# An attention, cross-attention and gated feed-forward block: head loops unrolled into periods, projections summed over heads in PSUM, split score blocks

**Trace summary.** The page is one execution under the profiler, slowest core; times in us unless marked ns, Lnnn a source line. Parts: engine busy times, 40 slices in busy tenths (PEclk is TensorE's granted clock), DMA queues, the critical chain, the costliest instruction groups (busy, mean ns, idle before and its releaser), DMA issues.

```text
span 339.2 us, 7039 instructions
## 1 busy us (share of the span) xinstructions
PE 320.8 (95%) x2048; PEld 287.2 (85%) x2048; DVE 292.0 (86%) x923; ACT 161.1 (47%) x496; POOL 164.5 (49%) x157
## 2 busy tenths in 40 slices
PE   5799799999999999999999999999999999999894
PEld 2579698999999999999999999999998878987772
DVE  0699999899989998999999989998999999978784
ACT  2486554555555555544444444444444335442351
POOL 0647756566656665654444444444446333413433
PEclk9999989999999999999999999999999999999999
DMA  6905202122211121011010110001101000000002
GB/s 209 407 23 154 81 13 64 62 65 63 62 62 62 62 62 62 31 34 31 31 34 31 33 34 32 31 31 31 31 31 33 0 3 0 1 33 3 0 14 79
DMA packets 9926, 17.98 MB, mean 53 GB/s; under 512 B 1200, under 2 KB 2224, under 8 KB 9776
## 3 DMA queue, kind: packets, MB, share of 16 engines
q1 hardware_dynamic: 9904, 17.71, 15.9%
HBM read 16.66 MB, written 1.05 MB: 52 GB/s over the span
## 4 chain that ended last, share of the span: by engine, by line
DVE 57%; issue 20%; ACT 10%; PE 6%; POOL 2%; DMA 2%; DVEq 1%; ACTq 1%; SPq 1%; POOLq 0%
DVE rope L671 12%; DVE rope L669 11%; DVE rope L670 7%; DVE head_lo L694 6%; ACT probs L929 5%; ACT probs L931 5%; DVE masked L679 3%; DMA stage<-w_qk_dram 2%; DVE stats L769 2%; DVE probs L689 2%; DVE acc L701 2%; DVE rinv L686 2%; DVE acc L779 2%; POOL rstd L1127 1%; DVE probs L688 1%
## 5 line engine op out<-in xcount | busy, mean ns | idle before, releaser
L1085 POOL TENSOR_TENSOR qk_lo<-stage,qk_hi 128x512 fp32r<-128x512 f32 x32 | 41.9, 1311 | 68.5 <-ACT qk_hi L911 68.5
L1092 POOL TENSOR_TENSOR qr<-rope 128x512 f32<-128x512 f32 x32 | 40.7, 1272 | 46.1 <-DVE rope L671 46.1
L929 ACT ACTIVATE probs<-masked,nmin 128x128 f32<-128x128 f32 x64 | 25.3, 395 | 69.2 <-DVE nmin L679 69.2
L1092 POOL TENSOR_TENSOR kr<-rope 128x512 f32<-128x512 f32 x32 | 41.3, 1292 | 25.5 <-DVE rope L671 25.5
L938 ACT ACTIVATE vals<-bank_vy 128x512 f32<-128x512 f32 x32 | 19.1, 596 | 55.0 <-PE bank_vy L344 54.7
L344 PE MATMUL bank_vy<-v_hi,x_hi 128*128 (+1 forms) x128 | 36.8, 288 | 0.8 <-DVE acc L701 0.7
L344 PE MATMUL bank_vy<-o_hi,head_hi 128*128 (+1 forms) x122 | 36.9, 302 | 0.0
L344 PE MATMUL bank_vy<-v_hi,x_lo 128*128 (+1 forms) x128 | 36.2, 282 | 0.0
L344 PE MATMUL bank_vy<-v_lo,x_hi 128*128 (+1 forms) x128 | 36.1, 282 | 0.0
L679 DVE CUSTOM_DVE_ANT_0 masked<-bank_s,mask 128x128 f32<-128x128 f32 (+1 forms) x128 | 34.1, 319 | 2.2 <-issue 1.0
L344 PE MATMUL bank_vy<-o_hi,head_lo 128*128 (+1 forms) x122 | 34.4, 282 | 0.0
(11 more groups left out here) (175 smaller groups left out, 967.2 us busy)
## 6 DMA issues: line engine op xcount, KB each, us to landing
stage<-w_qk_dram SPq DMA_DIRECT2D x32, 256.0 KB, 2.7
stage<-w_v_dram SPq DMA_DIRECT2D x8, 256.0 KB, 3.0
stage<-w_o_dram SPq DMA_DIRECT2D x8, 256.0 KB, 2.8
acc<-x_nat_dram SPq DMA_DIRECT2D x1, 1024.0 KB, 7.7
kr<-ctx_T_dram SPq DMA_DIRECT2D x2, 256.0 KB, 3.3
rope<-x_T_dram SPq DMA_DIRECT2D x1, 512.0 KB, 6.3
energy<-x_T_dram SPq DMA_DIRECT2D x1, 512.0 KB, 5.0
out_dram<-acc SPq DMA_DIRECT2D x2, 256.0 KB, 2.5
```

Source lines behind the costliest of these rows:

```text
L929: act.activation(probs[:, b, 0:S0], masked[:, b, 0:S0], ACT.Exp, bias=nmin[:, b, 0:1], scale=-1.0, accum_out=rsum[:, b, 0:1])
L1085: pool.tensor_tensor(weight_part(piece, it, slot, 1), staged(piece), weight_part(piece, it, slot, 0).bitcast(F32), ALU.subtract).then_inc( ...
L1092: pool.tensor_tensor(dst[:, slot % 2, :], rope[:, n, :], rope[:, n + 1, :], ALU.add).then_inc(rotated, 1)
```

**Starting point.**

- time before: 341.13 us, median of 3 runs (340.75 to 341.56)
- the profiled execution: 341.19 us, span 339.2 us
- TensorE (PE) busy: 320.8 us, 95% of the span, 2048 matmuls
- VectorE (DVE) busy: 292.0 us, 86%
- ScalarE (ACT) busy: 161.1 us, 47%
- GpSimd (POOL) busy: 164.5 us, 49%
- sum of the output projection into SBUF (`acc<-bank_vy,acc`): 30 times, 685 ns each
- residual added on TensorE in the tail (`bank<-acc,ident`): L416, 8 of the products with `bank_s`, 379 ns each

**Task.**

```python
q, k = _rope(q, k, offset=0)
valid = (j > i - WINDOW) & (j <= i)
scores = jnp.einsum('bhnd,bhkd->bhnk', q, k) * scale
scores = jnp.where(valid[None, None], scores, -jnp.inf)
att = jax.nn.softmax(scores, axis=-1)
out = jnp.einsum('bhnk,bhkd->bhnd', att, v)
y = jnp.einsum('bni,di->bnd', out, w_o)
...
x = _layernorm(x + _L0_attn_ref(x, L0_attn_w_qkv, L0_attn_w_o), axis=-1)
x = _layernorm(x + _L0_xattn_ref(x, ctx_1024, L0_xattn_Wq, L0_xattn_bq, L0_xattn_Wk, L0_xattn_bk), axis=-1)
x = _layernorm(x + _L0_ffn_ref(x, L0_ffn_weight, L0_ffn_gate_w, L0_ffn_A_w, L0_ffn_B_w), axis=-1)
```

**Patch.** The two loops are unrolled over 32 periods, so that every period can hold a piece of its own. The loads of tokens and of the first head's weights go ahead of the cross-attention's, and the cross-attention's scores and softmax move from the start into periods 5 to 14. The output projection of all heads sums in two PSUM banks of its own (`bank_y`); VectorE adds it to the tokens once for each group of tokens. The second score block is split into two of 64 queries by 128 keys, which write the two halves of the partitions. Scores of both sequences share one bank and so do their transposes; four transposes a head replace six; ScalarE copies the transposed probabilities in three parts. One reciprocal a step replaces two. The residual of the mixing and of the dense layer is put into the weights (a one on their diagonal). The side work of the first two sequences is dealt out, at most one piece a period, to periods 16 to 31.

```diff
+            sp.dma_start(x_first[:, 0, :], x_T[:, 0, 0:PAIR]).then_inc(xT_in[0], 16)
+            load_qk(0)
+            sp.dma_start(x_first[:, 1, :], x_T[:, 1, 0:PAIR]).then_inc(xT_in[1], 16)
             sp.dma_start(cosT[:, :], rope_cos).then_inc(tab_in, 16)
             sp.dma_start(sinT[:, :], rope_sin).then_inc(tab_in, 16)
+            sp.dma_start(cross_w[:, :], cross_wT).then_inc(ctx_in, 16)
+            sp.dma_start(ctx_sb, ctx_T).then_inc(ctx_in, 16)
+            load_qk(1)
+            load_v(0)
+            sp.dma_start(mask[:, :], score_mask).then_inc(mask_in, 16)
+            sp.dma_start(ident_pad[:, :], identity).then_inc(mask_in, 16)
+            load_qk(2)
+            sp.dma_start(x_second, x_T[:, :, PAIR:2 * PAIR]).then_inc(xT2_in, 16)
+            load_qk(3)
+            load_o(0)
...
+            load_qk(4)
+            load_v(1)
+            sp.wait_ge(xproj_ready, 4)
+            sp.dma_start(acc[:, :, :], x_nat).then_inc(nat_in, 16)
+            for p in range(1, UNITS - 4):
+                load_qk(p + 4)
+                if p % 2 and (p + 3) // 2 < GROUPS:
+                    load_v((p + 3) // 2)
+                if p % 2 == 0 and p // 2 < GROUPS:
+                    load_o(p // 2)
+            for part, done, count in ((B0, x3_done_act, 2), (B1, x3_done_act, 4), (T4, x3_done_act, 5),
+                                      (T5, x3_done_act, 6), (T6, x3_done, 1), (T7, x3_done, 2)):
...
+            def first_projections():
+                for k in range(KT):
+                    pe.wait_ge(hi_done[0], 1)
+                    pe.wait_ge(xhi_done, k + 1)
+                    for what, dst in enumerate((bank_q, bank_k)):
+                        pe.matmul(dst[:, :], qk_hi[:, 0, what, k, :], x_hi[:, k, tokens(0)],
+                                  start=(k == 0), stop=False)
+                for k in range(KT):
+                    pe.wait_ge(xlo_done, k + 1)
+                    for what, dst in enumerate((bank_q, bank_k)):
+                        pe.matmul(dst[:, :], qk_hi[:, 0, what, k, :], x_lo[:, k, tokens(0)], start=False, stop=False)
+                pe.wait_ge(lo_done[0], 1)
+                for what, (dst, ready) in enumerate(((bank_q, q_ready), (bank_k, k_ready))):
+                    for k in range(KT):
+                        mm = pe.matmul(dst[:, :], qk_lo[:, 0, what, k, :], x_hi[:, k, tokens(0)],
+                                       start=False, stop=(k == KT - 1))
+                    mm.then_inc(ready, 1)
...
+            def scores(u):
+                pe.wait_ge(q_rotated, u + 1)
+                pe.wait_ge(k_rotated, u + 1)
+                wait(pe, masked_done, 2 * u)
+                q, k = qr[:, u % 2, :], kr[:, u % 2, :]
                 for b in range(2):
                     o = b * SEQ
+                    pe.matmul(bank_s[:, o:o + S0], q[:, o:o + P], k[:, o:o + P], start=True, stop=True,
+                              skip_group_check=True)
                 for b in range(2):
+                    o = b * SEQ
+                    third, fourth = o + P, o + P + WINDOW
+                    near = k[:, o + WINDOW:o + P + WINDOW].rearrange("p (a n) -> p a n", a=2)[:, ::-1, :]
+                    pe.matmul(bank_s[0:WINDOW, o + S0:o + SW], q[:, third:fourth], near,
+                              start=True, stop=True, skip_group_check=True)
+                    mm = pe.matmul(bank_s[WINDOW:P, o + S0:o + SW], q[:, fourth:o + SEQ], k[:, third:o + SEQ],
+                                   start=True, stop=True, skip_group_check=True)
+                mm.then_inc(scores_ready, 1)
+            def transposes(u):
+                pe.wait_ge(probs_done, u + 1)
+                wait(pe, t_copied, u)
                 for b in range(2):
+                    p, o = probs[:, u % 2, b, :], b * SEQ
+                    pe.transpose(bank_t[:, o:o + P], p[:, S0:SW], ident)
+                    mm = pe.transpose(bank_t[:, o + P:o + SEQ], p[:, 0:S0], ident)
+                mm.then_inc(t_ready, 1)
+            def attend(u):
+                pair, j = u // 2 % 2, u % 2
+                wait(pe, head_done, u)
+                pe.wait_ge(v_copied, 2 * (u // 2) + 2)
+                pe.wait_ge(t_copied, u + 1)
+                for b in range(2):
                     o = b * SEQ
                     v = vals[:, pair, b, :, j * HD:(j + 1) * HD]
+                    pe.matmul(bank_o[:, o:o + P + WINDOW], v[:, 0, :], probs_T[:, b, P:TW],
                               start=True, stop=False, skip_group_check=True)
...
+            def out_project(u):
+                g, b, pair = group(u), u % 2, u // 2 % 2
+                if loads_vo(u):
+                    pe.wait_ge(lo_done[WO], g + 1)
+                pe.wait_ge(head_done, 2 * (u // 2) + 2)
+                if u == b and b < 2:
+                    pe.wait_ge(xproj_copied, 2)
+                if u == HALF + b:
+                    pe.wait_ge(x1_summed, 2 * b + 2)
                 for m in range(2):
                     c = b * SEQ + m * P
                     for j in range(2):
+                        slot = 2 * pair + j
+                        rhs = [o_part(w, g)[:, j * DM:(j + 1) * DM] for w in (o_hi, o_lo)]
+                        mm = three_passes(bank_y[b][:, m * DM:(m + 1) * DM],
+                                          (head_hi[:, slot, c:c + P], head_lo[:, slot, c:c + P]), rhs,
+                                          g == 0 and m == 0 and j == 0, g == GROUPS - 1 and m == 1 and j == 1,
+                                          skip_group_check=True)
                 mm.then_inc(y_ready, 1)
...
+            def dense(part, m):
+                i = part[0]
+                for k in range(KT):
+                    pe.matmul(bank_b[i][:, m * DM:(m + 1) * DM], x2_T(part)[:, k, m * P:(m + 1) * P],
+                              ffn_w[:, k, 0:DM], start=(k == 0), stop=False)
+            def low_rank(part, m):
+                return pe.matmul(bank_b[part[0]][:, m * DM:(m + 1) * DM], lora_tT(part)[:, m * P:(m + 1) * P],
+                                 lora_b[:, :], start=False, stop=True)
+            def feed_forward(part):
+                for m in range(part[1]):
+                    dense(part, m)
+                    mm = low_rank(part, m)
+                mm.then_inc(f_ready, part[1])
...
+            first_projections()
+            cross_project(0)
+            cross_project(1)
+            q_project(1)
+            k_project(1)
+            cross_project(2)
+            cross_project(3)
+            pe.wait_ge(mask_in, 32)
+            for p in range(UNITS):
+                scores(p)
+                v_project(p)
+                if p >= 4:
+                    out_project(p - 4)
+                between(p)
+                if p == 1:
+                    pe.wait_ge(xproj_copied, 4)
+                if p >= 1:
+                    transposes(p - 1)
+                if p + 2 < UNITS:
+                    q_project(p + 2)
+                    k_project(p + 2)
+                bank_o_free(p)
+                if p >= 1:
+                    attend(p - 1)
+            out_project(UNITS - 4)
+            transposes(UNITS - 1)
+            out_project(UNITS - 3)
+            attend(UNITS - 1)
+            out_project(UNITS - 2)
+            out_project(UNITS - 1)
+            pe.wait_ge(q_scaled, UNITS)
...
+            def mask_and_max(u):
+                dve.wait_ge(scores_ready, u + 1)
+                wait(dve, exp_done, u)
                 for b in range(2):
+                    dve.memset(carrier[0:1, 2 * u + b:2 * u + b + 1], 0.0)
+                    for c in range(2):
+                        o = b * SEQ + c * S0
+                        last = dve.tensor_tensor_reduce(masked[:, b, c * S0:(c + 1) * S0], bank_s[:, o:o + S0],
+                                                        mask[:, c * S0:(c + 1) * S0], -SCALE, 3e38, ALU.add, ALU.min,
+                                                        nmin[:, b, c:c + 1])
                     last.then_inc(masked_done, 1)
+            def normalise(u):
+                dve.wait_ge(exp_done, u + 1)
+                dve.reciprocal(rinv[:, :], rsum[:, :]).then_inc(rinv_done, 1)
+                dve.wait_ge(rinv_done, u + 1)
                 for b in range(2):
+                    for c in range(2):
+                        part = probs[:, u % 2, b, c * S0:(c + 1) * S0]
+                        last = dve.tensor_scalar(part, part, rinv[:, 2 * b + c:2 * b + c + 1], None, ALU.mult)
+                last.then_inc(probs_done, 1)
...
-            def add_output(it, slot):
-                wait(dve, y_ready, it, slot, 1, 1)
-                wait(dve, y_added, it, slot, 1, LOADED)
-                sums = rows((4 * half_of(it) + 2 * (slot % 2), 2)).rearrange("p m n -> p (m n)")
-                dve.tensor_tensor(sums, bank_vy[:, :], sums, ALU.add).then_inc(y_added, 1)
...
             def cross_normalise(b):
                 dve.wait_ge(xexp_done, b + 1)
```

(173 more changed lines are left out.)

1054 lines of the change are left out of this document (441 added, 613 removed).

**Predicted.** The prediction took TensorE alone to set the step once VectorE lost work. Savings of 6 us each from the steps, the start with cross-attention, and the tail gave 341 - 18 = 323 us, range 312 to 334.

**After the run.** Slower: a run takes 2.0% more time than it did.

The changed kernel takes 348.07 us (347.41 to 348.94, 4 runs) beside 341.14 us: 1.0205 times, with a 95% interval of 1.0175 to 1.0234. It is slower, clear of the spread of the runs, though the interval leaves open whether by 2%, and it is 25 us above the forecast of 323 us. The profiled execution took 347.41 us, with a span of 345.5 us.

The account below looks back on a forecast made before the run.

Parts of the forecast that it names:

- VectorE loses about 0.9 us a step, so TensorE sets the step alone: Every step: VectorE, nearly full, loses an addition of 685 ns and one reciprocal, about 0.9 us, leaving TensorE as the limit.
- A step of 8.05 to 8.5 us, taken as 8.3, 6 us in all: TensorE's steady step, 8.48 us before: two transposes fewer (0.22 us), split scores 0.88 to 1.32 us; 6 us less over 32 steps.
- Start and cross-attention together, 6 us less: Start: projections begin about 4 us earlier, softmax moves into VectorE's slack, TensorE's share of about 5 us stays; 6 us less.
- The tail and side work, another 6 us less: Tail: loses the residual products and the second pair's gating and feed-forward, which the periods take in; 6 us less.
- The rival written down, single banks and waits for shared banks at 9.0 us a step: Steps: TensorE waits for a chain from scores to transposes, side pieces add shared-bank waits; about 345 us; slower given 0.05.

**Why the prediction was wrong.**

The forecast was 323 us (312 to 334) with 0.93 for faster; the kernel went from 341.14 to 348.07 us. **The main cause: the change made GpSimd's weight differences run at the same time as VectorE operations that were held up beside them.** ScalarE now rounds the weights before the exponentials and not behind them, so GpSimd, which used to wait for it until VectorE had normalised, works straight through. The four normalising products of a head took 0.88 us from first to last with GpSimd held back, about 2.0 us beside it in nearly every head of the first half, and 4.14 us once near the start, with 3.6 us of idle TensorE behind it. VectorE, not TensorE, set the periods of the first half. With nothing added but waits that hold GpSimd's weight differences back until VectorE is through, the kernel took 338.31 us: 9.8 us less, and 0.9% below the kernel before. Half of this came before the sixth head, half in the ten heads behind it.

The hold-up makes 9.8 of the 25 us between forecast and result. From the times of the heads in the kernel with these waits, about 9 us more are tail and side work (6 us booked as gone, 2.6 us more behind the last head, 0.5 us more side work than the shorter step would leave), and about 3 us each are the step and the start with the cross-attention. Each of them alone would have left the kernel faster (323 + 9.8 = 333 us); the hold-up is the largest and the one that an experiment took away.

- *"VectorE loses about 0.9 us a step, so TensorE sets the step alone"*: this is the step that failed. It took VectorE's durations from the kernel before as fixed and put a hold-up at nothing. The work did go away, but in the first half 1.1 us a period came back as hold-up (2.0 for 0.9 us of products), beside 0.74 us in which VectorE waits for all four exponentials (0.4 to 0.6 us before, when it started after two). With the cross-attention's maxima or normalisation on top, the seventh to sixteenth head took 8.7 to 9.7 us each, 93.5 us together, and 88.8 us with the waits. The clues were in the trace of the kernel before: GpSimd's differences sat idle 68.5 us in all, behind ScalarE, which the change moved; and one normalising product near the start took 1.99 us instead of 0.29 us while GpSimd was at work. In the plain periods of the second half (without cross-attention or side work), where GpSimd has less to split, TensorE did set the step.
- *A step of 8.05 to 8.5 us, taken as 8.3, 6 us in all*: measured 8.38 us for 8.48 where TensorE sets it, about 3 us in all. Two transposes fewer gave their 0.22 us. The split score block ran its halves side by side, but the scores took 1.23 us and not 0.88 us; with full-width products instead, which leave out some scores, the plain period was 8.0 to 8.1 us and the kernel 344.25 us, 3.8 us less. The Trainium skill, TensorEngine Tiling (Array Packing), section "Key Properties", says that a change of the tiling mode drains TensorE. The trace agrees as far as it goes: 0.35 us a head were lost around the two changes, 0.15 us at the first and 0.20 us at the second, with no wait for another engine there. That it is the drain and nothing else, no run shows.
- *Start and cross-attention together, 6 us less*: in the kernel with all of GpSimd's waits the sixth head came 8.3 us earlier than before and the ten heads behind it, which hold the cross-attention, cost 5.0 us more than plain ones, which is just what the sum had for TensorE's share; together they leave 3.3 us. In the changed kernel itself the hold-ups ate all of it: 3.6 us earlier, then 8.4 us lost. Putting the cross-attention back ahead of the periods changed nothing (348.39 us), so its place is not the cause.
- *The tail and side work, another 6 us less*: the periods with side work came out even (-0.6 us) and the stretch behind the last head's rotation grew by 2.6 us. The sum took work off the tail and booked it as time; what it put at nothing is the waiting that the work had covered. The stretch in the kernel before and in the changed one (us; busy time of TensorE, its weight loads, VectorE, ScalarE, GpSimd; TensorE's granted clock; DMA share; GB/s):

```profile
292.56:339.20 46.64, 39.40 (x235) 32.80 (x233) 35.08 (x140) 17.19 (x54) 15.58 (x34) 1.00 0.07 23
```

```profile
296.31:345.50 49.19, 36.03 (x229) 30.69 (x227) 25.59 (x110) 18.57 (x58) 14.10 (x35) 0.96 0.06 22
```

TensorE has 3.4 us less work there and 5.9 us more without any. In the last two periods there are no projections to run under the chain of transposes, copies and attention, so TensorE stood idle for 1.1 and 1.2 us, then 2.2 and 1.5 us before the output projection and the first transposes of the last tokens; the kernel before had no gap over 0.75 us in its tail. With the order in the last two periods changed so that transposes and copies come earlier, the kernel took 337.43 us instead of 338.31 us, and the ranges of the two overlap. The rest is read from the traces and wasn't tried. This miss is nearly as large as the main cause.
- *The rival written down, single banks and waits for shared banks at 9.0 us a step*, had nearly the right time (345 us) and the wrong cause, so that is luck: in the plain periods of the second half TensorE has no gap at all, and the kernel with GpSimd's waits keeps every shared bank and takes 338.31 us.

The Trainium skill, SBUF — State Buffer, section "Who interferes with whom", describes the mechanism: VectorE and GpSimd share one pair of ports, whoever issues first has it for the whole instruction, and a VectorE operation competes for it when it runs in a two-port mode or reads two tensors of SBUF. The traces agree in the times: the in-place product with a per-partition factor took up to 2.42 us instead of 0.28 us (the GpSimd instruction beside it took 2.38 us), and the operation on two SBUF tensors 1.50 to 1.56 us instead of 0.48 us, while VectorE's products of a PSUM bank with a table stayed at 0.68 to 0.69 us beside GpSimd. Which mode VectorE was in, and the ports themselves, no trace shows.

**What to carry to other kernels.**

Before a change that starts GpSimd's work earlier, look at which VectorE operations will then run beside it: in-place products on SBUF and operations on two SBUF tensors were held here for most or all of a GpSimd instruction, and "idle before" on GpSimd may be what keeps them apart. The hold-up doesn't show as idle time: VectorE looks busy, and only the mean of a group (423 for 284 ns) gives it away. Semaphore waits that delay GpSimd until these operations are through gave 9.8 us net here, but only once all of them were guarded: with the normalisation guarded alone the hold-up moved to the next operation, and the gain was 3.2 us. When side work is moved out of a tail, ask what runs under the chains that stay behind, and don't book work taken away as time.

**What the runs showed of the hardware that was not expected.**

- GpSimd and VectorE: the 128 normalising products took 46.3 us beside GpSimd and 28.2 us with it held back, the same instructions on the same data. The longest single one went from 2.42 us to 0.46 us.
- Half-wide float32 products on the two halves of the array start within 0.01 us of each other, but the four of a head, with the changes to them and back, take 0.79 us (0.59 + 0.10 + 0.10) against the 0.44 us of two full-width products.
- Behind the idle stretches in the tail of the changed kernel (2.21, 1.48 and 0.48 us between 315 and 324 us) the granted clock of TensorE fell: it was at its lower level of 1.2 GHz for part of this window (mean 0.57, the number behind the five engines' busy times in the row), and four mixing products took 1.71 us, where four dense products of the same shape took 0.87 us at full clock 6 us later. The tail of the kernel before had a granted clock of 1.00 throughout.

```profile
317.92 0.39 PE L270 MATMUL bank_y<-o_hi,head_hi 128*128 128x256 f32 x1 [2.21 <-DVE head_lo L645]
...
322.54 0.41 PE L416 MATMUL bank_q<-ident_pad,acc 128*128 128x128 f32 x2 [1.48 <-DVE acc L720]
```

```profile
324.00:328.00 4.00, 3.56 (x13) 2.40 (x12) 1.90 (x7) 0.67 (x2) 2.34 (x6) 0.57 0.00 0
```
